# A half spectrum with mirrored rows in the first transform of a 2D FFT stage

## The chip, the cores and the metric

The kernel runs on one core of one Trainium2 chip. The metric is the device time of one execution in microseconds (us). A core has a matrix engine (TensorE, "PE" in the profile, with its weight loads as "PEld"), three engines for elementwise work (VectorE "DVE", ScalarE "ACT", GpSimd "POOL") and SyncE ("SP"), which here only issues DMAs. Each engine works through its own list of instructions in order; semaphores tie the lists together.

## The reference, cut to what matters

Thirty-two images of 128x128 pixels and 64 channels go through two layers. The change lies in the second one, in the "global mixer" that works on 32 of the channels:

```python
# layer 0:  x = x + conv3x3(quantised(|group_norm(x)|)) + b
# layer 1:  x = x + proj(concat(window_attention(g[..., :32]), global_mixer(g[..., 32:])))
def _global_mixer(x2, amp_w, amp_b, pha_w, pha_b):
    xc = x2.transpose(0, 3, 1, 2)
    fre = jnp.fft.rfft2(xc, axes=(-2, -1), norm='backward')
    amp, pha = jnp.abs(fre), jnp.angle(fre)
    amp_fea = amp * cw(amp_w) + cw(amp_b)
    pha_fea = pha * cw(pha_w) + cw(pha_b)
    real = amp_fea * jnp.cos(pha_fea) + 1e-08
    imag = amp_fea * jnp.sin(pha_fea) + 1e-08
    out = jax.lax.complex(real, imag) + 1e-08
    return jnp.abs(jnp.fft.irfft2(out, s=(h, w), axes=(-2, -1))).transpose(0, 2, 3, 1)
```

## The kernel before

**The loop.** Images are pipelined by one: a loop of 31 passes does layer 1 of image i and layer 0 of image i+1; a section ahead of the loop does layer 0 of the first image alone, one behind it layer 1 of the last. There is no scheduler: the order on each engine is the order in which the code of that engine is written (`block.tensor`, `block.scalar`, `block.vector`, `block.gpsimd`, `block.sync`), and each step waits on counting semaphores (`Signal`). PSUM holds three large tiles and two small ones, handed out in turn to the jobs of `plan_section`; a job waits until the job three places ahead of it in the list of large tiles is emptied (`slots.emptied`).

**The forward transform.** For each image, 32 channels are handled in two halves of 16 (`hf`), each half in four groups of four channels (g = 0 to 3 and 4 to 7). For a group PE first multiplies `gf` by the cosine and sine matrix `dft_h` (L592, one matmul of 256 output columns for each channel: 128 frequencies, real and imaginary); here this is called **f1**. ACT copies the result from PSUM into one of two halves of the tile `y` (L864, counted by `act_y`). PE then multiplies `y` by `dft_w_re` and `dft_w_im`, 130 columns each (L605, L606), here **f2**; ACT copies that into the planes of the spectrum (L879, here **z**). A float32 matmul shows as two PE instructions in the profile, so one f1 group is 8 of them and one f2 group is 16.

**Where it stands.** Half hf = 1 is transformed in the middle of an image's attention units, right after unit 8, in the order f1(4), f1(5), f2(4), f1(6), f2(5), f1(7), f2(6), f2(7); this is the *middle stage*. Half hf = 0 of the next image is transformed at the end of the section, where the first two attention units of the next image are prepared between the groups: f1(0), project(0) (L655, L659), f1(1), f2(0), f1(2), f2(1), scores(0) (L675), project(1), f1(3), f2(2), f2(3), maxima(0) (L684), scores(1); this is the *end stage*. Both run 32 times.

**The other engines there.** In the end stage ACT's list is y(0), the copies of project(0) (L932, L937, L944), queries(0) (L956), y(1), z(0), y(2), z(1), the copies of project(1), y(3), queries(1), z(2), z(3). VectorE does queries (L1284), value_rest (L1274, counted by `dve_v`) and row_max (L1267) of the two units. In the middle stage VectorE has nothing to do between its last work on the convolution and the elementwise work on the spectrum (L1262), which starts when all four z are there. Of the PSUM tiles, f1(2) takes the one that value_rest(0) empties, project(1) the one that z(1) empties, and f2(3) the one that value_rest(1) empties. On SyncE, `place_v(1)` (L500) waits for value_rest(1), and the loads of the image after next (L489) stand behind it.

**The inverse transform** (L624, L625) contracts over the frequencies with the matrix `inv_h`.

Of the kernel before, what the change touches and what calls it, by code (L numbers as in the profile page):

```python
# [29 lines left out]
KW = W // 2 + 1  # L30
# [47 lines left out]
def constants():  # L78

    k = np.arange(128)  # L80
    turn = np.outer(k, k) % 128

    cos = np.where(turn % 64 == 32, 0.0, np.cos(2 * np.pi * turn / 128))
    sin = np.where(turn % 64 == 0, 0.0, np.sin(2 * np.pi * turn / 128))
    kw, im = slice(0, KW), slice(1, KW - 1)
    gain = np.full((KW, 1), 2.0)
    gain[0] = gain[-1] = 1.0
    row = np.arange(128)
    f = np.float32
    out = {  # L90
        "c_ident": np.eye(128), "c_eye2": np.tile(np.eye(TOK), (1, 2)),
        "c_dft_h": np.concatenate([cos, -sin], 1),
        "c_dft_w_re": np.concatenate([cos[:, kw], -sin[:, kw]], 1),
        "c_dft_w_im": np.concatenate([sin[:, kw], cos[:, kw]], 1),
        "c_inv_h": np.concatenate([cos, sin], 1) / 128,
        "c_inv_w": np.concatenate([gain * cos[kw], -2 * sin[im]], 0) / 128,
        "c_group": (row[:, None] % C // 2 == row[None, :] % C // 2) / 4.0,
        "c_ones": np.ones((128, 128)),
        "c_head": (np.arange(2 * CA)[:, None] % CA // HC == np.arange(HEADS)[None, :]) * 1.0,
    }  # L100
    out = {n: np.ascontiguousarray(a.astype(f)) for n, a in out.items()}
    return out


def build(nc, d, out):
    B = d["x"].shape[0]
    with ExitStack() as ctx:
# [27 lines left out]
        act_gf = signal("act_gf", 16)  # L135
        pe_f1 = signal("pe_f1", 8)
        act_y = signal("act_y", 8)
        pe_f2 = signal("pe_f2", 8)
        act_z = signal("act_z", 8)
        pe_qkv = signal("pe_qkv", UNITS)  # L140
# [49 lines left out]


        ident = sb("ident", [128, 128])
        dft_h = sb("dft_h", [128, 256])
        dft_w_re = sb("dft_w_re", [128, 2 * KW])
        dft_w_im = sb("dft_w_im", [128, 2 * KW])
        inv_h = sb("inv_h", [128, 256])
# [335 lines left out]
        def _(eng):  # L532
# [8 lines left out]
            def program(i, layer1, layer0, slots):  # L541
# [43 lines left out]
                def forward(hf, img, nxt):  # L585
                    eng.wait_ge(act_gf.sem, act_gf.now(img, 8 * hf + 8))
                    for g in range(4 * hf, 4 * hf + 5):
                        if g < 4 * hf + 4:
                            eng.wait_ge(*slots.emptied(i, "f1", g, nxt))
                            p = slots.get("f1", g, nxt)  # L590
                            for c in range(4):
                                last = nc.tensor.matmul(p[:, c * 256:(c + 1) * 256], gf[:, 4 * (g % 4) + c, :],  # L592
                                                        dft_h[:, :], start=True, stop=True)
                            last.then_inc(pe_f1.sem, 1)
                        if nxt and g == 0:
                            project(0, img, 1)
                        if g == 4 * hf:
                            continue
                        eng.wait_ge(*slots.emptied(i, "f2", g - 1, nxt))
                        p = slots.get("f2", g - 1, nxt)  # L600
                        eng.wait_ge(act_y.sem, act_y.now(img, g))
                        for c in range(4):
                            o = p[:, (c // 2) * 512 + (c % 2) * 2 * KW:][:, 0:2 * KW]
                            yc = y[:, (g - 1) % 2, c * 256:(c + 1) * 256]
                            nc.tensor.matmul(o, yc[:, 0:128], dft_w_re[:, :], start=True, stop=False)  # L605
                            last = nc.tensor.matmul(o, yc[:, 128:256], dft_w_im[:, :], start=False, stop=True)  # L606
                        last.then_inc(pe_f2.sem, 1)

                        if nxt and g == 2:
                            scores(0, img, 1)  # L610
                            project(1, img, 1)
                        if nxt and g == 4:
                            maxima(0, img, 1)
                            scores(1, img, 1)
# [201 lines left out]
        def _(eng):  # L816
# [9 lines left out]
            def program(i, layer1, layer0, slots):  # L826
# [33 lines left out]
                def forward(hf, img, nxt):  # L860
                    for g in range(4 * hf, 4 * hf + 5):
                        if g < 4 * hf + 4:
                            eng.wait_ge(pe_f1.sem, pe_f1.now(img, g + 1))
                            act(y[:, g % 2, :], slots.get("f1", g, nxt)[:, :], ACT.Copy).then_inc(act_y.sem, 1)  # L864
                        if nxt and g == 0:
                            queries_values(0, img, 1)
                            keys(0, img, 1)
# [212 lines left out]
        def _(eng):  # L1080
# [22 lines left out]
            def program(i, layer1, layer0, slots):  # L1103
# [173 lines left out]
                def queries(u, img):  # L1277
# [7 lines left out]
                                               ALU.mult)  # L1285
                    last.then_inc(dve_qm.sem, 1)

                def normalise(u, s):
                    eng.wait_ge(pe_pv.sem, pe_pv.now(i, 2 * u + s + 1))
                    p = slots.get("pv", 2 * u + s)[:, 0:2 * 4 * PVS]  # L1290
# [39 lines left out]
                if layer1:  # L1330
                    for u in range(UNITS):
# [37 lines left out]
                        if u == MIDDLE:  # L1369
                            mixed(0)  # L1370
                            if layer0:
                                conv(range(1, 2))
                else:
                    input0(range(8))
                    column_means(0)
# [21 lines left out]
                    if layer0 and 1 <= j < 9:  # L1397
                        normal(j - 1)
                if layer0:
                    for u in range(2):  # L1400
                        queries(u, n)
                        value_rest(u, n, 1)
                        row_max(u, n, 1)
                if layer0:
                    assert step0.made == step0.per, ("dve_step0", step0.made)
                if layer1:
# [99 lines left out]
```

## Time and profile before

| | |
|---|---|
| device time, three runs | 11681.98, 11695.56, 11696.95 us (median 11695.56) |
| the profiled execution | 11682.45 us, its span in the trace 11680.6 us |
| busy: PE / PEld / DVE / ACT / POOL | 86% / 68% / 67% / 60% / 27% of the span |
| mean granted TensorE clock | 0.92 of full speed |
| f1 (L592), PE busy | 510.2 us |

A row of the groups gives line, engine, operation, tiles, output and input shapes, count, then busy us, the mean ns of one, and the idle time of the engine just before them with what ended it. A row of a timeline gives start, length, engine, line and count of merged instructions, and in brackets the engine's idle time before it and its releaser. A row of windows gives the stretch, its length, the busy time of each engine with its number of instructions, and the granted clock (1.00 is 2.4 GHz, 0.50 is 1.2 GHz).

### The profile page before, as it was taken

The numbers are of one execution on the slowest core, as the hardware profiler recorded it, in microseconds if no ns is written. First come the engines' busy times: TensorE is split into PE (matmuls) and PEld (weight loads), VectorE is DVE, ScalarE is ACT, GpSimd is POOL, SyncE is SP. The second block draws the span as 40 slices with busy tenths as digits, with TensorE's granted clock in tenths as the row PEclk, the third lists the DMA queues.
The fourth block names the chain that finished last, engine by engine and source line by source line (L and its number), as shares of the span: only waits on it lengthen the run. The fifth ranks groups of instructions, "written<-read, shape, count | busy, mean of one in ns | idle before, by whom it ended". The sixth has DMA issues, their size and how long they took to land.

```text
span 11680.6 us, 233170 instructions
## 1 busy us (share of the span) xinstructions
PE 9996.6 (86%) x92418; PEld 7930.8 (68%) x92418; DVE 7814.1 (67%) x11209; ACT 6975.6 (60%) x9665; POOL 3158.1 (27%) x1551
## 2 busy tenths in 40 slices
PE   6888888888888888888888888888888888888887
PEld 4666666666666666666666766666666666666666
DVE  5677676676766766667667676676676766766665
ACT  4556665566655666556666556665566655666555
POOL 1223232232222322223223222232232222322222
PEclk8999999999999999999999999999999999999998
DMA  2101111011111111110111101111011110111101
GB/s 43 35 21 23 35 37 35 21 23 36 37 35 25 18 36 36 36 30 13 37 36 36 36 18 26 36 37 35 21 23 36 37 35 21 23 36 37 36 21 21
DMA packets 1695777, 354.70 MB, mean 30 GB/s; under 512 B 1626000, under 2 KB 1629072, under 8 KB 1694608
## 3 DMA queue, kind: packets, MB, share of 16 engines
q1 hardware_dynamic: 1620880, 204.15, 11.5%
q10 hardware_dynamic: 73728, 134.25, 3.0%
q8 instruction: 821, 13.45, 0.5%
q14 instruction: 348, 2.85, 0.1%
HBM read 136.87 MB, written 134.22 MB: 23 GB/s over the span
## 4 chain that ended last, share of the span: by engine, by line
issue 38%; PE 29%; POOL 13%; DVE 12%; ACT 7%; ACTq 1%; SPq 1%; DMA 0%; POOLq 0%; DVEq 0%
POOL pr L1440 8%; PE large L728 6%; PE large L802 4%; DVE qm L1284 2%; PE large L592 2%; PE large L655 2%; PE large L719 2%; PE large L675 2%; PE large L659 1%; DVE g L1327 1%; PE large L732 1%; PE large L582 1%; PE small L699 1%; PE large L558 1%; ACT pr L1009 1%
## 5 line engine op out<-in xcount | busy, mean ns | idle before, releaser
L1440 POOL TENSOR_TENSOR pr<-pr 128x1024 bf16<-128x1024 f32 x1024 | 2023.9, 1976 | 6345.2 <-ACT pr L1009 6325.0
L728 PE MATMUL large<-qm,ks 128*128 128x256 f32 x8192 | 2911.6, 457 | 116.9 <-issue 110.6
L1009 ACT ACTIVATE pr<-large 128x1024 f32<-128x1024 f32 x1024 | 1048.7, 1024 | 1239.8 <-PE large L732 1227.1
L675 PE MATMUL large<-ks,qm 128*128 128x128 bf16 x8192 | 741.5, 259 | 954.7 <-ACT qm L956 579.0
L728 PEld LDWEIGHTS large<-qm,ks 128*128 128x128 f32 x8192 | 1447.2, 221 | 134.1 <-issue 133.4
L1284 DVE TENSOR_SCALAR qm<-qs,head 64x512 f32<-64x512 f32 x1024 | 919.8, 936 | 905.4 <-PE large L732 521.6
L1267 DVE TENSOR_REDUCE mx<-large 128x16 f32<-128x1024 f32 x1024 | 1205.6, 1219 | 451.3 <-PE large L675 439.1
L732 PEld LDWEIGHTS large<-mt,pick 128*128 128x128 bf16 x8192 | 874.2, 107 | 744.3 <-issue 186.6
L675 PEld LDWEIGHTS large<-ks,qm 128*128 128x128 bf16 x8192 | 641.4, 116 | 987.8 <-issue 986.5
L732 PE MATMUL large<-mt,pick 128*128 128x128 bf16 x8192 | 1215.4, 233 | 0.0
L571 PE MATMUL large<-qp,conv_w 128*128 128x512 bf16 x4608 | 1043.4, 380 | 14.7 <-DVE qp L1188 14.7
L944 ACT ACTIVATE ks<-large,b_k 32x512 f32<-32x512 f32 x1024 | 697.7, 681 | 577.0 <-PE large L732 568.3
L699 PE MATMUL small<-vt,pr 128*128 128x34 bf16 x32768 | 981.3, 178 | 29.0 <-POOL pr L1440 27.7
L699 PEld LDWEIGHTS small<-vt,pr 128*128 128x128 bf16 x32768 | 951.1, 97 | 50.7 <-issue 36.6
L971 ACT ACTIVATE cat<-small,b_v 64x256 f32<-64x256 f32 x1024 | 476.9, 466 | 583.3 <-PE small L709 576.1
L571 PEld LDWEIGHTS large<-qp,conv_w 128*128 128x128 bf16 x4608 | 441.4, 97 | 511.6 <-issue 18.1
L1262 DVE TENSOR_SCALAR planes<-planes 128x1040 int32<-128x1040 int32 x320 | 226.8, 726 | 710.8 <-ACT planes L879 641.5
L956 ACT ACTIVATE qm<-qs,head 64x512 f32<-64x512 f32 x1024 | 683.4, 714 | 12.9
L932 ACT ACTIVATE qs<-large,b_q 64x512 f32<-64x512 f32 x512 | 348.8, 681 | 563.7 <-PE large L659 562.3
L1166 DVE BATCH_NORM_STATS2 bn<-xt 128x6 f32<-128x512 f32 x1024 | 646.7, 682 | 50.9 <-ACT xt L837 42.1
L1195 DVE SCALAR_TENSOR_TENSOR xt<-large,conv_step,xt 128x1024 f32<-128x1024 f32 x256 | 327.1, 1278 | 465.5 <-PE large L571 464.5
L1298 DVE TENSOR_TENSOR y<-small,rz 64x128 f32<-64x128 f32 x2048 | 589.5, 288 | 49.4
(138 smaller groups left out, 19128.1 us busy)
## 6 DMA issues: line engine op xcount, KB each, us to landing
gfo<-x SPq DMA_DIRECT2D x512, 256.0 KB, 4.1
out<-planes ACTq DMA_DIRECT2D x512, 256.0 KB, 2.2
vt<-vs SPq DMA_DIRECT2D x2048, 32.0 KB, 2.9
qm<-pos_t SPq DMA_DIRECT2D x16, 64.0 KB
ks<-c_eye SPq DMA_DIRECT2D x16, 32.0 KB
xt<-L_conv_W SPq DMA_DIRECT2D x2, 144.0 KB
dft_h<-c_dft_h SPq DMA_DIRECT2D x1, 128.0 KB
inv_h<-c_inv_h SPq DMA_DIRECT2D x1, 128.0 KB
```

Source lines behind the costliest of these rows:

```text
L571: last = nc.tensor.matmul(p[:, k * 512:(k + 1) * 512], conv_w[:, t, :], qp[:, w0:w0 + 4, t // 3:t // 3 + H], start=t == 0, stop=t == 8)
L675: last = nc.tensor.matmul(p[:, (2 * a + hp) * 128:(2 * a + hp + 1) * 128], q_hi, k_hi, start=True, stop=True)
L699: last = nc.tensor.matmul(o, words[:, part::2], vt[:, u % 2, vpart, 4 * s + a, :, 17 * hp:17 * hp + 17], start=(part, vpart) == (1, 0), st ...
L728: nc.tensor.matmul(o, ks[:, u % 2, 4 * s + a, :], qm[:, u % 2, 4 * s + a, :], start=True, stop=False)
L732: last = nc.tensor.matmul(o[:, hp * 128:(hp + 1) * 128], pick[:, m * TOK:(m + 2) * TOK], mt[:, u % 2, :], start=False, stop=hp == 1)
L944: last = act(tokens(ks[s * CA:(s + 1) * CA, u % 2, :, s * TOK:(s + 1) * TOK]), windows(p[64 + s * CA:64 + (s + 1) * CA, 0:512]), ACT.Identity,
L956: last = act(qm[0:64, u % 2, :, h * TOK:(h + 1) * TOK], q, ACT.Copy, scale=head[:, h:h + 1])
L1009: act(pr[:, s, :, :], slots.get("st", 2 * u + s)[:, :].rearrange("p (a n) -> p a n", a=4), ACT.Exp)\
L1166: last = v.bn_stats(bn[:, 2 * j + k, :], chunk(xt, j)[:, k * 512:(k + 1) * 512])
L1267: v.tensor_reduce(mx[:, u % 2, s * 16:(s + 1) * 16], slots.get("sm", 2 * u + s, nxt)[:, :].rearrange("p (n j) -> p n j", j=TOK), AX.X, ALU ...
L1284: last = v.tensor_scalar(qm[0:64, u % 2, :, h * TOK:(h + 1) * TOK], q, head[:, h:h + 1], None, ALU.mult)
L1440: eng.tensor_tensor(w.bitcast(bf16)[:, 0::2], w, w.bitcast(bf16)[:, 1::2], ALU.subtract)\
```

## The change

The input of the first transform is real, so the rows of frequencies 65 to 127 are the conjugates of those of 63 to 1. The change has PE compute frequencies 0 to 64 alone: `dft_h` has 2 x 65 columns in place of 256, and four channels' results of 130 columns lie in PSUM as those of f2 do. ACT copies 2 x 65 of each channel into the first 65 places of each 128 of `y` (128x520 in place of 128x1024). VectorE then fills the other 63 places with two instructions for each group (`mirror`): a copy of the real part and a negated copy of the imaginary part, both from places 1 to 63, in rising order. Place 65+n so holds frequency 127-n, and the rows of `inv_h` are put into that order. PE's f2 waits for the mirror (`dve_y`) in place of the copy (`act_y`).

```diff
-        "c_dft_h": np.concatenate([cos, -sin], 1),
+        "c_dft_h": np.concatenate([cos[:, kw], -sin[:, kw]], 1),
...
-        "c_inv_h": np.concatenate([cos, sin], 1) / 128,
+        "c_inv_h": np.concatenate([cos, sin], 1)[order] / 128,
...
-                                last = nc.tensor.matmul(p[:, c * 256:(c + 1) * 256], gf[:, 4 * (g % 4) + c, :],
-                                                        dft_h[:, :], start=True, stop=True)
+                                o = p[:, (c // 2) * 512 + (c % 2) * 2 * KW:][:, 0:2 * KW]
+                                last = nc.tensor.matmul(o, gf[:, 4 * (g % 4) + c, :], dft_h[:, :], start=True, stop=True)
...
-                        eng.wait_ge(act_y.sem, act_y.now(img, g))
+                        eng.wait_ge(dve_y.sem, dve_y.now(img, g))
...
-                            act(y[:, g % 2, :], slots.get("f1", g, nxt)[:, :], ACT.Copy).then_inc(act_y.sem, 1)
+                            v = slots.get("f1", g, nxt)[:, :].rearrange("p (b n) -> p b n", b=2)[:, :, 0:4 * KW]
+                            o = y[:, g % 2, :].rearrange("p (b m k) -> p b m k", b=2, m=4)[:, :, :, 0:KW]
+                            act(o, v.rearrange("p b (m k) -> p b m k", m=4), ACT.Copy).then_inc(act_y.sem, 1)
...
+                def mirror(g, img):
+
+                    eng.wait_ge(act_y.sem, act_y.now(img, g + 1))
+                    yc = y[:, g % 2, :].rearrange("p (c r k) -> p c r k", c=4, r=2)
+                    v.tensor_copy(yc[:, :, 0, KW:128], yc[:, :, 0, 1:KW - 1])
+                    v.tensor_scalar(yc[:, :, 1, KW:128], yc[:, :, 1, 1:KW - 1], -1.0, None, ALU.mult)\
+                     .then_inc(dve_y.sem, 1)
...
+                            for g in range(4, 8):
+                                mirror(g, i)
...
-                    for u in range(2):
-                        queries(u, n)
-                        value_rest(u, n, 1)
-                        row_max(u, n, 1)
+                    mirror(0, n)
+                    queries(0, n)
+                    value_rest(0, n, 1)
+                    mirror(1, n)
+                    mirror(2, n)
+                    row_max(0, n, 1)
+                    queries(1, n)
+                    mirror(3, n)
+                    value_rest(1, n, 1)
+                    row_max(1, n, 1)
```

VectorE's list at the end stage before (`qm<-qs` is queries, `vs<-large` value_rest, `mx<-large` row_max; the square brackets name the semaphores waited for):

```order
L1284 TENSOR_SCALAR qm<-qs,head 64x8x64 [waits act_qv]
L1284 TENSOR_SCALAR qm<-qs,head 64x8x64
L1274 TENSOR_TENSOR vs<-large,vs 128x256 [waits act_k]
L1266 ISA
L1267 TENSOR_REDUCE mx<-large 128x16 [waits pe_sm]
L1266 REGISTER_ALU
L1267 TENSOR_REDUCE mx<-large 128x16 [waits pe_sm]
L1281 REGISTER_ALU
L1284 TENSOR_SCALAR qm<-qs,head 64x8x64 [waits act_qv]
L1284 TENSOR_SCALAR qm<-qs,head 64x8x64
L1274 TENSOR_TENSOR vs<-large,vs 128x256 [waits act_k]
```

And the same place now, from queries(0) to value_rest(1), where L1296 and L1297 are the mirror and the old steps have moved down a few lines:

```order
L1288 TENSOR_SCALAR qm<-qs,head 64x8x64 [waits act_qv]
L1288 TENSOR_SCALAR qm<-qs,head 64x8x64
L1278 TENSOR_TENSOR vs<-large,vs 128x256 [waits act_k]
L1296 COPY y<-y 128x4x63 [waits act_y]
L1297 TENSOR_SCALAR y<-y 128x4x63
L1296 COPY y<-y 128x4x63 [waits act_y]
L1297 TENSOR_SCALAR y<-y 128x4x63
...
L1288 TENSOR_SCALAR qm<-qs,head 64x8x64 [waits act_qv]
L1288 TENSOR_SCALAR qm<-qs,head 64x8x64
L1296 COPY y<-y 128x4x63 [waits act_y]
L1297 TENSOR_SCALAR y<-y 128x4x63
L1278 TENSOR_TENSOR vs<-large,vs 128x256 [waits act_k]
```

The mirrors of groups 1 and 2 now stand ahead of row_max(0), and that of group 3 between queries(1) and value_rest(1); that of group 0 stands ahead of all of them.

## Rows read from the trace of the kernel before

**Rows 1.** The page, busy time of each engine and its share of the span.
```profile
PE 9996.6 (86%) x92418; PEld 7930.8 (68%) x92418; DVE 7814.1 (67%) x11209; ACT 6975.6 (60%) x9665; POOL 3158.1 (27%) x1551
```

**Rows 2.** The page, the chain that ended last, shares by engine.
```profile
issue 38%; PE 29%; POOL 13%; DVE 12%; ACT 7%; ACTq 1%; SPq 1%; DMA 0%; POOLq 0%; DVEq 0%
```

**Rows 3.** Groups by line and shape, whole run (columns as told above).
```profile
L592 PE MATMUL large<-dft_h,gfo 128*128 128x256 f32 x2048 | 510.2, 396 | 98.4 <-ACT gfo L856 98.4
...
L864 ACT ACTIVATE y<-large 128x1024 f32<-128x1024 f32 x256 | 262.0, 1024 | 249.0 <-PE large L592 247.5
...
L879 ACT ACTIVATE planes<-large 128x260 f32<-128x260 f32 x512 | 169.3, 383 | 143.3 <-PE large L606 143.3
```

**Rows 4.** Timeline of the first middle stage (start us, us, engine, instruction, idle).
```profile
343.02 3.72 PE L592 MATMUL large<-dft_h,gfo 128*128 128x256 f32 x16 [0.76 <-ACT gfo L856]
345.05 1.02 ACT L864 ACTIVATE y<-large 128x1024 f32<-128x1024 f32 x1 [2.15 <-PE large L592]
346.58 0.39 PE L605 MATMUL large<-dft_w_re,y 128*128 128x130 f32 x2
...
348.36 1.89 PE L592 MATMUL large<-dft_h,gfo 128*128 128x256 f32 x8
...
357.18 0.59 PE L728 MATMUL large<-qm,ks 128*128 128x256 f32 x2
```

**Rows 5.** Source views of two VectorE lines: count, min/median/max ns, first and last start.
```profile
L1151 DVE TENSOR_SCALAR st<-st x64: 152/154/155, 87.6 to 11304.7; 128x1 f32<-128x1 f32 x64
...
L1254 DVE TENSOR_SCALAR planes<-planes x64: 670/677/2416, 286.0 to 11626.7; 128x1008 f32<-128x1008 f32 x64
```

**Rows 6.** Timelines of POOL alone: its first work behind a middle and an end stage.
```profile
360.69 2.40 POOL L1454 TENSOR_TENSOR planes<-planes 128x1040 f32<-128x1040 f32 x1 [52.18 <-ACT planes L983]
...
540.30 1.90 POOL L1440 TENSOR_TENSOR pr<-pr 128x1024 bf16<-128x1024 f32 x1 [82.92 <-ACT pr L1009]
```

**Rows 7.** Timeline of the first end stage in the loop.
```profile
510.36 1.99 PE L592 MATMUL large<-dft_h,gfo 128*128 128x256 f32 x8 [2.37 <-ACT gfo L856]
512.19 1.02 PE L655 MATMUL large<-g,w_qk 128*128 128x512 f32 x2
...
515.07 0.87 DVE L1284 TENSOR_SCALAR qm<-qs,head 64x512 f32<-64x512 f32 x2 [9.17 <-ACT vs L937]
...
516.46 0.42 DVE L1274 TENSOR_TENSOR vs<-large,vs 128x256 bf16<-128x256 f32 x1 [0.53 <-ACT ks L944]
...
517.81 1.02 ACT L864 ACTIVATE y<-large 128x1024 f32<-128x1024 f32 x1
...
519.18 0.39 PE L605 MATMUL large<-dft_w_re,y 128*128 128x130 f32 x2
...
521.89 1.12 PE L655 MATMUL large<-g,w_qk 128*128 128x512 f32 x2
...
526.26 1.02 ACT L864 ACTIVATE y<-large 128x1024 f32<-128x1024 f32 x1
526.26 0.43 DVE L1274 TENSOR_TENSOR vs<-large,vs 128x256 bf16<-128x256 f32 x1 [0.52 <-ACT ks L944]
...
527.43 0.46 PE L605 MATMUL large<-dft_w_re,y 128*128 128x130 f32 x2
```

**Rows 8.** Timeline at the loop's edge behind that stage.
```profile
534.21 1.22 PE L728 MATMUL large<-qm,ks 128*128 128x256 f32 x2 [3.73 <-issue]
```

**Rows 9.** Windows, PE and PEld on L592 alone, from the start of two end stages.
```profile
510.36:513.96 3.60, 2.07 (x9) 1.56 (x10) 1.00 0.06 22
871.67:875.27 3.60, 3.60 (x8) 2.52 (x8) 0.50 0.06 22
```

**Rows 10.** Windows of all engines, between middle stages: two single images, then thirty.
```profile
2148.50:2513.67 365.17, 314.88 (x2889) 249.46 (x2889) 247.14 (x350) 217.96 (x302) 97.81 (x48) 0.92 0.15 30
5410.28:5768.69 358.41, 310.76 (x2889) 247.18 (x2889) 241.70 (x350) 217.96 (x302) 100.26 (x48) 0.92 0.15 31
343.02:11178.81 10835.79, 9357.54 (x86640) 7423.99 (x86641) 7335.95 (x10500) 6539.06 (x9060) 2955.25 (x1440) 0.92 0.15 30
```

More of the change, by code:

```diff
@@ L88, in constants @@
     row = np.arange(128)
+    order = np.concatenate([np.arange(KW), np.arange(127, KW - 1, -1)])
     f = np.float32
@@ L137, in build @@
         act_y = signal("act_y", 8)
+        dve_y = signal("dve_y", 8)
         pe_f2 = signal("pe_f2", 8)
@@ L192, in build @@
         ident = sb("ident", [128, 128])
-        dft_h = sb("dft_h", [128, 256])
+        dft_h = sb("dft_h", [128, 2 * KW])
         dft_w_re = sb("dft_w_re", [128, 2 * KW])
```

## Prediction

> **What bounds the kernel now.** I began with the busy shares: PE has 86% of the span, DVE 67%, ACT 60% [rows 1]. The chain of waits spreads the end over all of them (PE 29%, POOL 13%, DVE 12%, ACT 7%, and 38% that no wait explains) [rows 2], so no engine bounds the whole, and a saved microsecond counts only in a stage where its engine ends last. The groups by line size the target: f1 keeps PE busy for 510.2 us and its copies ACT for 262.0 [rows 3]. Then the two stages in which f1 stands, in order of time.
>
> In the middle stage PE never pauses from 343.02 to 357.18 [rows 4]: 14.16 us for four f1 and four f2 groups, and the next attention unit (L728) follows without a gap. The other 31 look the same. This stage is bound by PE. In the end stage PE is just as full up to f2(1) at 519.18, but from 521.89 it goes by ACT: f2(3) starts at 527.43, right behind the end of y(3) at 526.26 + 1.02 = 527.28 [rows 7]. Here a shorter matmul helps only as far as ACT's chain moves with it.
>
> **Prices.** *f1.* The f2 group that starts at 346.58 is 16 PE instructions of 130 columns and ends its issue at 348.36 [rows 4]: 0.111 us each. f1 becomes the same shape, so 8 x 0.111 = 0.89 us for a group. Before, of the stage's 14.16 us the four f2 groups take 7.12 and the first two f1 groups, up to 346.58, 3.56, which leaves 1.74 for each of the other two; the first has 0.08 of start-up. So 1.82 becomes 0.98 and 1.74 becomes 0.89. *The copy a* has 520 elements. ACT's copy takes 0.383 us for 260 and 1.024 for 1024 elements [rows 3]; the line through them gives 0.60. Its bounds are these two rows; I take 0.60, since the runs of 65 are those of the 260 row. *The mirror m* is two DVE instructions of 4 x 63 elements in SBUF. A 128x1 instruction takes 0.154 us, and L1254, which moves 16 x 63 elements out of places 1 to 63, 0.677 [rows 5]; the line gives 0.284 for 252, so 0.57 the pair. Two queries in a row (0.87 [rows 7]) show that pairs overlap little; I take m = 0.55, with bounds of 2 x 0.154 = 0.31 and 2 x 0.677 = 1.35. L1254 also shows 2.416 us at worst; POOL is then at work, but in both stages it is idle, for 52.18 and 82.92 us [rows 6]. *Hops.* ACT to DVE 0.04, DVE or ACT to PE 0.14 (527.28 to 527.43).
>
> **Middle stage.** Before, y(4) starts 345.05 - 343.02 = 2.03 us after f1(4). Its last f1 instruction starts 7 x 0.105 us earlier and is 0.10 shorter, so 1.19. Then 0.04 + a + m + 0.14: f2(4) starts at 2.52. PE is through f1(5) at 0.98 + 0.89 = 1.87 and now waits 0.65 us, which it never did. From there PE is full again: f2(4) 1.78, f1(6) 0.89, f2(5) 1.78, f1(7) 0.89, f2(6) and f2(7) 3.56, in all 8.90, so the stage ends at 11.42 in place of 14.16. The later mirrors hide behind f2 groups: y(7) can start 0.2 us behind f1(7), and is mirrored 0.2 + 0.04 + 1.15 + 0.14 = 1.53 behind it, while f2(6) takes 1.78; the cover is 0.25. DVE has nothing else there. Gain 14.16 - 11.42 = 2.74, at 32 stages 87.7 us. All that follows in the image (the copies z, DVE's spectrum work, POOL, the V loads on SP) hangs on PE and z here, so it moves with them.
>
> **End stage.** f1(0) lets project(0) start 0.84 earlier, and with it ACT's copies, queries(0) and y(1): 517.81 becomes 516.97. y(1) ends at 517.57, its mirror at 518.16, f2(1) starts at 518.30 in place of 519.18: 0.88 gained, with PE waiting some 1.2 us for it. (f1(2) ahead of it waits for value_rest(0), which ends at 516.46 + 0.42 - 0.84 = 516.04; it costs nothing, as f1(2) is through by 517.1.) project(1), which waits for z(1), moves from 521.89 to 521.01 and y(3) from 526.26 to 525.38. y(3) ends at 525.98; mirror(3) is done at 526.57; and value_rest(1), which stood ready at 526.26 before, is now queued behind that mirror and ends at 526.57 + 0.45 = 527.02. f2(3) needs both and starts at 527.16 in place of 527.43. Of 0.88 only 0.27 is left, and PE waits 1.7 us ahead of f2(3). 32 x 0.27 = 8.6 us. Also queued behind mirrors on DVE: row_max(0), behind mirror(2), whose y(2) is there by 518.9, so the mirror is done by 519.5, ahead of the scores (520.7). SP's place_v(1) and the loads behind it start 0.3 later; PE asks for those loads only after its restart at the loop's edge, which costs it 3.73 us anyway [rows 8], so I price this at nothing; without that cover it would be 0.3 x 31 = 9 us.
>
> **Starts at the low clock.** 12 of the 32 end stages start with f1(0) at a granted 0.50 (1.2 GHz), as the second of the two window rows; the other 20 look like the first [rows 9]. There a group of f1 takes some 3.6 us and would take 1.8, so ACT's chain gains 0.8 more: 12 x 0.8 = 9.6 us.
>
> The rest is free: the constants are loaded once, the inverse's rows are only reordered, ACT's instructions keep their number, and DVE's 512 new ones lie where it waits.
>
> **Sum.** 87.7 + 8.6 + 9.6 = 106 us. Against the profiled execution's own 11682.45 that gives 11576.5; the median of the runs is 13 us above that one. I say 11580.
>
> With x = a + m the middle stage gains 3.89 - x and the end stage 2.57 - 2x, until at x = 1.4 the cover of the last mirror is gone too. The lower bounds (x = 0.69) give 3.20 + 1.19, so 140 + 10 = 150 us less: 11532. With the upper ones (x = 2.37) the middle stage keeps 1.52 - 0.97 = 0.55 and the end stage loses 2.17: 11682 + 52 - 10 = about 11724.
>
> **The rivals.** *The clock takes another course.* From one middle stage to the next two images with the same 2889 PE instructions took 365.17 and 358.41 us, both at a mean granted 0.92 [rows 10]; an image comes out some us longer or shorter by where its stretches at 0.50 fall, and a stage that is 2.7 us shorter shifts all of them. Against the mean image of 10835.79 / 30 = 361.2 us [rows 10] the best is 2.8 shorter, the worst 4.0 longer. If half of that befalls every image in one direction, the result is 106 + 45 = 151 us gained, 11530 (chance 0.12), or 106 - 62 = 44, 11640 (0.15).
>
> *The new gaps bring the low clock on.* PE now waits 1.2 and 1.7 us in an end stage that ran through. The gap of 2.37 ahead of f1(0) was followed by the low clock in 12 of 32 cases, and the 3.73 at the loop's edge by L728 at 1.22 us in place of 0.59 [rows 4, 8, 9]; the 0.76 ahead of the middle stage was not [rows 4]. If 1.7 does it, f2(3) and what follows cost about 1.8 us more, 31 times, 56 us: 11632. The Trainium skill ("TensorE: Matmul & The Clock Gate", Part 1) says that the low clock is the default and that activity releases it, which speaks against a change that takes work from PE and puts waits in; by that rule the trace agrees for the longer gaps. I give it 0.10, since 1.7 is shorter than both gaps that did it.
>
> *The mirror's chain eats the gain, and the kernel is slower.* y, the mirror's two instructions and value_rest(1) now stand in a row ahead of f2(3) and of the first f2 of each middle stage. With the formulas above the sum turns at x = 2.0, that is if the copy stays at 1.02 and each mirror instruction takes 0.5; at x = 2.37 the time is 11724. For it: short strided runs, and DVE's 2.416 us at worst. Against it: L1254 has the same runs, and POOL is idle. 0.04.
>
> *f1 doesn't get shorter*, if loading the weights bounds a matmul of 130 columns. f2 loads weights of the same size and keeps 0.111 us, so this is out.
>
> **How the numbers follow.** The forecast (11580, give or take 35) has 0.59, the clock's two courses 0.12 and 0.15, the new gaps 0.10, the slower chain 0.04. The range that leaves out about 2 in 10 goes from 11520 to 11645: it holds the forecast with x from 0.7 to 1.5 and most of the three clock cases. A measurement of this kernel can tell some 0.2%, 23 us. Faster by more than that (below 11672) covers all but the slow chain and the far end of the clock cases: 0.91; within it 0.05; slower 0.04.
>
> **What would show it.** Right, if in the later trace an f1 group takes 0.9 us of PE, the copy 0.6 and the mirror's pair 0.55; if the middle stage lasts 11.4 us with one PE wait of 0.6 for DVE ahead of f2(4) and none later; if f2(3) starts 16.8 us behind f1(0) in place of 17.07, with PE idle 1.7 us ahead of it for DVE; and if the granted clock stays at 1.00 through that gap. Wrong, if the instructions are so and the images are still not 3.3 us shorter on average: then the time is given back behind the stages, by the clock.

## The result, and the profile after

| | before | after |
|---|---|---|
| device time, median of four runs | 11692.55 us | 11510.31 us (11502.15 to 11524.78) |
| ratio, 95% interval | | 0.9847 (0.983 to 0.9864) |
| profiled execution | 11682.45 us | 11512.85 us |
| mean granted TensorE clock | 0.920 | 0.925 |

The kernel is 182 us faster by the medians and 169.6 by the profiled executions; 106 were forecast, and 11510 lies below the range of 11520 to 11645.

The page of the kernel after, busy time by engine and, further down, the chain that ended last. They answer to [rows 1, 2]: PE lost 256 us of busy time, and the chain spreads as it did. DVE's busy time rose by only 22 us, though the mirrors alone come to 74.8 + 72.8 us less the overlap within each pair, so the rest of its work took some 100 us less.

```profile
PE 9741.0 (85%) x92418; PEld 7723.3 (67%) x92418; DVE 7835.8 (68%) x11721; ACT 6868.7 (60%) x9665; POOL 3141.7 (27%) x1551
...
issue 37%; PE 27%; POOL 13%; DVE 11%; ACT 9%; SPq 2%; DMA 1%; ACTq 1%; POOLq 0%; DVEq 0%
```

Groups by line and shape, whole run (columns as in [rows 3]); f1 is L595 now, the copy y L868, the mirror L1296 and L1297.

```profile
L595 PE MATMUL large<-dft_h,gfo 128*128 128x130 f32 x2048 | 296.0, 293 | 103.9 <-ACT gfo L858 100.2 <-DVE vs L1278 3.7
...
L868 ACT ACTIVATE y<-large 128x520 f32<-128x520 f32 x256 | 157.3, 614 | 121.5 <-PE large L595 119.9
L1296 DVE COPY y<-y 128x252 f32<-128x252 f32 x256 | 74.8, 292 | 715.6 <-ACT y L868 715.6
L1297 DVE TENSOR_SCALAR y<-y 128x252 f32<-128x252 f32 x256 | 72.8, 284 | 0.0
```

The first middle stage, all engines (it answers to [rows 4]).

```profile
346.31 2.05 PE L595 MATMUL large<-dft_h,gfo 128*128 128x130 f32 x16 [0.76 <-ACT gfo L858]
347.50 0.61 ACT L868 ACTIVATE y<-large 128x520 f32<-128x520 f32 x1 [1.32 <-PE large L595]
348.14 0.29 DVE L1296 COPY y<-y 128x252 f32<-128x252 f32 x1 [6.79 <-ACT y L868]
348.35 0.28 DVE L1297 TENSOR_SCALAR y<-y 128x252 f32<-128x252 f32 x1
...
348.69 0.49 PE L607 MATMUL large<-dft_w_re,y 128*128 128x130 f32 x2 [0.33 <-DVE y L1297]
...
357.73 0.59 PE L730 MATMUL large<-qm,ks 128*128 128x256 f32 x2
```

It lasts 357.73 - 346.31 = 11.42 us, and the other 31 last the same to within 0.07 us. PE waits once, for the mirror ahead of f2(4), and not again. The copy takes 0.61 us and the mirror's second instruction ends 348.35 + 0.28 - 348.14 = 0.49 us behind the start of its first.

An end stage at the full clock (it answers to [rows 7]): f1(0); y(1), its mirror, f2(1); y(3), its mirror, value_rest(1), f2(3).

```profile
861.68 1.16 PE L595 MATMUL large<-dft_h,gfo 128*128 128x130 f32 x8 [2.37 <-ACT gfo L858]
...
868.30 0.61 ACT L868 ACTIVATE y<-large 128x520 f32<-128x520 f32 x1
...
869.16 0.28 DVE L1297 TENSOR_SCALAR y<-y 128x252 f32<-128x252 f32 x1
...
869.59 0.46 PE L607 MATMUL large<-dft_w_re,y 128*128 128x130 f32 x2 [0.99 <-DVE y L1297]
...
876.74 0.61 ACT L868 ACTIVATE y<-large 128x520 f32<-128x520 f32 x1
877.39 0.29 DVE L1296 COPY y<-y 128x252 f32<-128x252 f32 x1 [1.16 <-ACT y L868]
877.59 0.28 DVE L1297 TENSOR_SCALAR y<-y 128x252 f32<-128x252 f32 x1
877.79 0.42 DVE L1278 TENSOR_TENSOR vs<-large,vs 128x256 bf16<-128x256 f32 x1
878.27 0.49 PE L607 MATMUL large<-dft_w_re,y 128*128 128x130 f32 x2 [1.20 <-DVE vs L1278]
```

f2(1) starts 7.91 us behind f1(0) and f2(3) 16.59. PE's new gaps are 0.99 and 1.20 us.

So the stages do what was forecast. To find the rest I cut 30 images of each trace at five points: the first f1 of the middle stage, the first attention matmul (L730) behind it, f1(0) of the end stage, the last PE instruction of the end stage, and PE's restart behind the loop's edge. Mean us per image:

| | middle stage | half image behind it | end stage | loop's edge | half image ahead of the next | sum |
|---|---|---|---|---|---|---|
| before | 14.15 | 152.66 | 21.33 | 3.69 | 169.37 | 361.19 |
| after | 11.42 | 150.63 | 20.68 | 2.80 | 170.14 | 355.67 |
| difference, 30 images | -82 | -61 | -19 | -27 | +23 | -166 |
| forecast, 30 images | -82 | 0 | -17 | 0 | 0 | -99 |

The remaining 4 us lie in the first and the last image. The two stages were forecast to within 3 us. The loop's edge and the half image that follows it nearly cancel. The whole surprise is the half image behind the middle stage, in which no instruction was changed: units 9 to 15 and the layer's tail take 2.0 us less on average. In the kernel before its 31 passes take 150.6 to 154.0 us; in the kernel after, 9 take 148.3 to 148.8, 9 take 149.7 to 150.2 and 13 take 152.2 to 153.2.

Windows show what sets these lengths. First one such half image of the kernel before, whole, then its stretches from 0 to 25, from 25 to 55 and from 105 to 130 us (stretch, its length, busy us and instructions of PE, PEld, DVE, ACT and POOL, granted clock, DMA share, GB/s).

```profile
718.79:871.67 152.88, 135.12 (x1223) 99.73 (x1221) 116.87 (x155) 82.28 (x111) 45.99 (x22) 0.95 0.12 32
718.79:743.79 25.00, 23.25 (x201) 15.84 (x200) 20.00 (x18) 18.15 (x26) 11.67 (x6) 1.00 0.06 7
743.79:773.79 30.00, 27.45 (x283) 20.17 (x282) 29.15 (x36) 16.71 (x26) 11.31 (x6) 0.94 0.09 10
...
823.79:848.79 25.00, 20.21 (x118) 15.72 (x117) 17.04 (x28) 13.37 (x14) 0.00 (x0) 0.86 0.05 20
```

The same windows in two half images of the kernel after.

```profile
4272.10:4424.97 152.87, 135.12 (x1222) 99.76 (x1220) 116.41 (x155) 82.20 (x111) 46.02 (x22) 0.95 0.11 32
4272.10:4297.10 25.00, 23.25 (x201) 15.83 (x200) 19.56 (x18) 18.16 (x26) 11.68 (x6) 1.00 0.05 7
4297.10:4327.10 30.00, 27.45 (x283) 20.19 (x282) 29.15 (x36) 16.70 (x26) 11.32 (x6) 0.94 0.08 10
...
4377.10:4402.10 25.00, 20.20 (x118) 15.74 (x117) 17.05 (x28) 13.36 (x14) 0.00 (x0) 0.86 0.05 20
...
2846.24:2994.55 148.31, 132.82 (x1222) 97.86 (x1220) 111.57 (x155) 82.22 (x111) 45.73 (x22) 0.96 0.12 33
2846.24:2871.24 25.00, 23.26 (x194) 16.09 (x193) 19.48 (x23) 16.58 (x25) 11.49 (x5) 0.93 0.05 7
2871.24:2901.24 30.00, 30.00 (x319) 21.22 (x317) 27.87 (x37) 20.89 (x31) 12.16 (x6) 1.00 0.08 10
...
2951.24:2976.24 25.00, 19.59 (x107) 13.56 (x106) 15.71 (x24) 13.49 (x13) 0.00 (x0) 0.93 0.12 42
```

The half image at 4272.10 is that of the old kernel over again: the clock falls in the same windows, each window holds the same 201, 283 and 118 matmuls, and the length is the same to 0.01 us. So the changed code by itself does not make this half shorter. In the one at 2846.24 the low clock comes in the first 25 us (0.93 in place of 1.00), which costs 7 matmuls (194 for 201), and the next 30 us run at the full clock, which brings 36 (319 for 283); PE is busy for all 30.00 us there and for 27.45 in the others. It ends 4.56 us earlier. The places of the low stretches differ from one length to the next, and the kernel after meets places that its forerunner never met.

The clock is not alone in this. DVE's same 155 instructions keep it busy for 116.41 us in the half image at 4272.10 and for 111.57 in the one at 2846.24; over the 30 half images the mean is 115.63 us before and 112.87 after. Up to 14.8 us these two half images run alike on every engine, to within 0.06 us. Then the clock falls in the second alone, as the next 3 us of each show:

```profile
4286.90:4289.90 3.00, 3.00 (x48) 2.57 (x47) 2.92 (x7) 0.94 (x1) 0.00 (x0) 1.00 0.02 5
...
2861.04:2864.04 3.00, 3.00 (x13) 2.18 (x12) 2.92 (x7) 0.00 (x0) 0.00 (x0) 0.50 0.02 5
```

PE gets through 13 matmuls there in place of 48. ACT waits for PE and POOL for ACT, so POOL's next L1460 starts 19.62 us into the half image in place of 17.96, and DVE's L1224 no longer starts beside it:

```profile
4290.06 1.90 POOL L1460 TENSOR_TENSOR pr<-pr 128x1024 bf16<-128x1024 f32 x1 [6.06 <-ACT pr L1013]
4290.71 1.80 DVE L1224 TENSOR_SCALAR planes<-planes 128x1040 f32<-128x1040 f32 x1
...
2864.84 0.70 DVE L1224 TENSOR_SCALAR planes<-planes 128x1040 f32<-128x1040 f32 x1
2865.86 2.72 POOL L1460 TENSOR_TENSOR pr<-pr 128x1024 bf16<-128x1024 f32 x1 [7.73 <-ACT pr L1013]
```

L1224 takes 0.70 us in place of 1.80 and L1225 behind it 1.24 in place of 2.85, which puts DVE 2.7 us ahead. Nor does the clock always differ first. The half images at 2136.06 (149.74 us) and 7829.48 (152.34 us) run alike, low stretches included, up to 92.3 us, where POOL's L1460 and DVE's L1258 start within 0.02 us of each other:

```profile
2228.32 2.45 POOL L1460 TENSOR_TENSOR pr<-pr 128x1024 bf16<-128x1024 f32 x1 [0.63 <-ACT pr L1013]
2228.34 0.68 DVE L1258 TENSOR_SCALAR planes<-planes 128x1008 f32<-128x1008 f32 x1
...
7921.76 1.90 POOL L1460 TENSOR_TENSOR pr<-pr 128x1024 bf16<-128x1024 f32 x1 [0.63 <-ACT pr L1013]
7921.78 2.42 DVE L1258 TENSOR_SCALAR planes<-planes 128x1008 f32<-128x1008 f32 x1
```

In the first POOL's instruction takes 2.45 us and DVE's 0.68, in the second 1.90 and 2.42, and the second half image ends 2.6 us later. So the length goes with where the clock falls and with which DVE instructions meet one of POOL; how the 2.0 us are shared between the two is not shown.

### The profile page after: what moved, and what is told of

The parts are those of the page before. It is cut to its first block, busy times and chain, and to the rows that moved or that the text cites. A ratio compares the mean times of both kernels' runs of the same rounds, so it can differ in the third digit from the quotient of the medians.

```text
span 11511.0 us, 233714 instructions
## 1 busy us (share of the span) xinstructions
PE 9741.0 (85%) x92418; PEld 7723.3 (67%) x92418; DVE 7835.8 (68%) x11721; ACT 6868.7 (60%) x9665; POOL 3141.7 (27%) x1551
## 3 DMA queue, kind: packets, MB, share of 16 engines
q14 instruction: 349, 2.86, 0.1%
## 4 chain that ended last, share of the span: by engine, by line
issue 37%; PE 27%; POOL 13%; DVE 11%; ACT 9%; SPq 2%; DMA 1%; ACTq 1%; POOLq 0%; DVEq 0%
POOL pr L1460 7%; PE large L730 6%; PE large L804 4%; PE large L573 2%; PE large L657 2%; PE large L721 2%; PE large L661 2%; ACT ks L948 1%; PE large L677 1%; DVE g L1339 1%; PE small L701 1%; DVE qm L1288 1%; PE large L734 1%; PE large L584 1%; DMA gfo<-x 1%
## 5 line engine op out<-in xcount | busy, mean ns | idle before, releaser
L1460 POOL TENSOR_TENSOR pr<-pr 128x1024 bf16<-128x1024 f32 x1024 | 2017.9, 1971 | 6302.1 <-ACT pr L1013 6283.1
L730 PE MATMUL large<-qm,ks 128*128 128x256 f32 x8192 | 2887.3, 454 | 91.2 <-issue 84.0
L730 PEld LDWEIGHTS large<-qm,ks 128*128 128x128 f32 x8192 | 1433.4, 219 | 106.1 <-issue 105.9
L1288 DVE TENSOR_SCALAR qm<-qs,head 64x512 f32<-64x512 f32 x1024 | 812.1, 831 | 694.1 <-PE large L734 560.5
L661 PEld LDWEIGHTS large<-w_v,y 128*128 128x128 f32 x3584 | 471.6, 192 | 215.6 <-issue 215.6
```

The lines of the kernel that those rows point to most:

```text
L661: last = nc.tensor.matmul(p[:, 512 + 64 * t:512 + 64 * (t + 1)], win[:, 128 * t:128 * t + 128], w_v[:, :], start=True, stop=True)
L730: nc.tensor.matmul(o, ks[:, u % 2, 4 * s + a, :], qm[:, u % 2, 4 * s + a, :], start=True, stop=False)
L1288: last = v.tensor_scalar(qm[0:64, u % 2, :, h * TOK:(h + 1) * TOK], q, head[:, h:h + 1], None, ALU.mult)
L1460: eng.tensor_tensor(w.bitcast(bf16)[:, 0::2], w, w.bitcast(bf16)[:, 1::2], ALU.subtract)\
```

## The experiments

Theory 1: the missing 63 us come from where the low clock falls in the half image behind a middle stage that has another length. Theory 2: the changed code, or the new order of DVE and ACT, makes that half shorter. Theory 3 came up on the way: more PE work in the stage keeps the clock up. The runs show whether that half follows the timing of the work; they do not tell the clock's part in it from that of DVE and POOL. In all that follows the means are over 30 images, cut as above; each ratio is to runs of the kernel before on the same chip, whose medians went from 11658.96 to 11686.24 us.

| kernel | middle stage | half image behind | end stage | loop's edge | half image ahead | ratio (95%) |
|---|---|---|---|---|---|---|
| old code, 6 channel pairs left out | 11.96 | 149.03 | 21.63 | 3.50 | 168.97 | 0.9827 (0.9803 to 0.985) |
| old code, 4 left out | 12.85 | 151.82 | 20.87 | 3.23 | 168.95 | 0.9914 (0.9889 to 0.994) |
| old code, 2 left out | 13.26 | 152.22 | 21.33 | 3.85 | 169.06 | 0.9958 (0.9942 to 0.9973) |
| change in the middle stage only | 11.48 | 150.85 | 20.96 | 3.21 | 169.43 | 0.9858 (0.9836 to 0.9879) |
| change in the end stage only | 14.15 | 152.86 | 20.22 | 2.79 | 169.29 | 0.9952 (0.9935 to 0.997) |
| after, 2 pairs repeated | 12.31 | 148.68 | 19.84 | 2.80 | 170.10 | 0.979 (0.9769 to 0.9811) |
| after, 4 repeated | 13.21 | 153.46 | 20.08 | 3.15 | 168.51 | 0.9953 (0.9936 to 0.9969) |
| after, 6 repeated | 14.10 | 152.11 | 20.67 | 3.14 | 168.72 | 0.9961 (0.9949 to 0.9973) |
| after, first mirror delayed | 12.21 | 148.27 | 20.56 | 2.86 | 170.27 | 0.9805 (0.9789 to 0.9822) |
| after, end stage reordered | 11.42 | 151.56 | 19.21 | 3.58 | 168.67 | 0.9809 (0.9792 to 0.9825) |
| the same, 2 pairs repeated | 12.31 | 149.41 | 18.34 | 3.21 | 169.06 | 0.9768 (0.9751 to 0.9784) |

**The stage made as long as it was.** In the changed kernel PE repeats six channel pairs at the end of each middle stage.

```diff
+                        if g == 8:
+                            for r in range(6):
+                                nc.tensor.matmul(o, yc[:, 0:128], dft_w_re[:, :], start=True, stop=False)
+                                last = nc.tensor.matmul(o, yc[:, 128:256], dft_w_im[:, :], start=False, stop=True)
                         last.then_inc(pe_f2.sem, 1)
```

> The changed kernel with six channel pairs of the last f2 group of each middle stage computed once more (6 x 0.445 us of PE, the result as before). Middle stage 14.09 us, as long as before the change, with f1, copy and mirror still those of the change. Theory 1 (the missing 63 us come from where the stretches at the low clock fall in the half image behind a middle stage that is 2.7 us shorter): that half image is back at about 152.7 us and the time at 11510 + 32 x (2.67 + 2.0) = about 11660. Theory 2 (the changed code or the new order of DVE and ACT makes that half image shorter): it stays at 150.6 us and the time is 11510 + 85 = 11595.

11617.07 us, where before took 11660.55. The half image is back at 152.11, 1.5 of the 2.0 us, with all of the changed code in place. That is against theory 2. The ratio of 0.9961 lies between the two forecasts (11660 would be 0.997, 11595 would be 0.992), nearer to theory 1.

**The old code with less PE work.** No f1, copy, mirror or order is touched.

```diff
+                            if g > 5 and c > 1:
+                                continue
                             yc = y[:, (g - 1) % 2, c * 256:(c + 1) * 256]
```

> The kernel before, whose three last f2 groups of each middle stage leave out channels 2 and 3 (six channel pairs of 0.445 us), so its result is wrong and no instruction outside f2 differs from before. The middle stage becomes 14.15 - 2.67 = 11.48 us, nearly the 11.42 of the changed kernel, without a mirror, without a shorter f1 and with the end stage and its order as they were. Theory 1 (the missing 63 us come from where the stretches at the low clock fall in the half image behind a middle stage that is 2.7 us shorter): the way from the middle stage to the end stage falls from 152.7 to about 150.6 us here too, and the time is 11692 - 32 x (2.67 + 2.0) = about 11543, a ratio of 0.987. Theory 2 (the changed code or the new order of DVE and ACT makes that half image shorter): it stays at 152.7, and the time is 11692 - 85 = 11607, a ratio of 0.993.

11495.72 us, 190 less than before on the same chip. The stage got only 2.2 us shorter (PE now waits for ACT's y), yet the half image behind it lost 3.6. Theory 2 falls: the half image gets shorter without any of the change.

**One stage at a time.** The other stage computes 128 frequencies as before, into the new order of columns, and waits for `act_y`.

> The change in the middle stage alone: the end stage computes all 128 frequencies again (columns in the new order, no mirror, old order of DVE). Middle stage 11.42, end stage as before (21.33 us on average). If the middle stage alone brings the unforeseen gain behind it (theory 1): 11692 - 32 x (2.73 + 2.0) = 11541, a ratio of 0.987. If the gain behind it comes with the end stage's new order: 11692 - 87 = 11605, 0.9925.

11521.18 us: the middle stage alone carries the unforeseen gain (150.85).

> The change in the end stage alone: the middle stage computes all 128 frequencies again (14.15 us, no mirror). My steps give 8.6 + 9.6 = 18 us, with nothing at the loop's edge: 11674, a ratio of 0.9985. If the loop's edge keeps the 0.89 us that it lost in the changed kernel and the image behind it does not give them back: 11692 - 30 x (0.64 + 0.89) = 11646, 0.996. Theory 1: the half image behind the middle stage stays at 152.7 us; theory 2, with the end stage's order as the cause: 150.6 and another 63 us less.

11631.67 us, a ratio of 0.9952 in place of my 0.9985, or of 0.996 with the gain at the loop's edge kept. The half image stays at 152.86, as it should. The end stage gains 1.1 us in place of 0.6, since fewer of the 32 (5 for 12) start f1(0) at the low clock. The loop's edge keeps its gain of 0.9.

**Two pairs repeated.** As above, with `range(2)`.

> The changed kernel with two channel pairs of the last f2 group of each middle stage computed once more (2 x 0.445 us of PE, the result as before). Middle stage 11.42 + 0.89 = 12.31 us. Theory 2 (lasting gain of the changed code): the half image behind it stays at 150.6 us, time 11510 + 32 x 0.89 = 11539, a ratio to before of 0.987. Theory 1 (places of the low clock): the half image takes another length, between the 150.6 of 11.42 and the 152.7 of 14.15, and not in proportion; time anywhere from 11539 to 11602, 0.987 to 0.992.

11446.94 us: 64 channel pairs more than the changed kernel, and 63 us faster than it. The half image fell to 148.68 and 29 of 31 now take 148.0 to 148.8; two end stages in place of 15 start at the low clock. Both theories, as I had put them, made this kernel slower than the changed one; of the two only theory 1 can be kept, with a wider span.

**A wait in place of the work.** Does the repeated work hold the clock up, or does only the later start count?

```diff
                     eng.wait_ge(act_y.sem, act_y.now(img, g + 1))
+                    if g == 4:
+                        v.tensor_reduce(st[:, 15:16], gf[:, 0:11, 0:64], AX.XY, ALU.max)
```

> The changed kernel with one more DVE instruction (a maximum over 704 elements, some 0.88 us) ahead of the first mirror of each middle stage. PE has no more work than in the changed kernel, it only waits 0.33 + 0.88 us ahead of f2(4); the stage takes 12.3 us, as with two repeated channel pairs. So far the half image behind the middle stage took 150.63 us behind a stage of 11.42, 149.03 behind 11.96, 148.68 behind 12.31 and 152.11 behind 14.10. Theory 1 (its length depends on the length of the stage alone, whatever fills it): about 148.7 us, and the time is about 11447, a ratio to before of 0.979. Theory 3 (the repeated matmuls themselves keep the clock up): without them the half image is at 150.6 or longer, and the time is 11510 + 32 x 0.88 = 11538, 0.987.

11459.37 us, ratio 0.9805. The timeline of a middle stage and the window of the half image behind it:

```profile
705.18 2.05 PE L595 MATMUL large<-dft_h,gfo 128*128 128x130 f32 x16 [0.76 <-ACT gfo L858]
...
707.01 0.89 DVE L1296 TENSOR_REDUCE st<-gfo 128x1 f32<-128x704 f32 x1 [6.79 <-ACT y L868]
...
708.35 0.49 PE L607 MATMUL large<-dft_w_re,y 128*128 128x130 f32 x2 [1.13 <-DVE y L1299]
```

```profile
717.39:865.57 148.18, 132.60 (x1222) 97.86 (x1221) 111.83 (x155) 82.27 (x111) 45.87 (x22) 0.97 0.12 33
```

PE idles 1.13 us ahead of f2(4) and does no more work than in the changed kernel, and 30 of 31 half images take 148.1 to 148.7. An added wait made the kernel some 50 us faster. Theory 3 is not needed. With the repeated pairs the same length stands, here one of that kernel:

```profile
353.48:501.66 148.18, 132.64 (x1222) 97.90 (x1220) 111.46 (x155) 82.28 (x111) 45.79 (x22) 0.97 0.12 33
```

**Four pairs repeated.**

> The changed kernel with four channel pairs of the last f2 group of each middle stage computed once more, middle stage 13.20 us. So far the half image behind the middle stage took 150.63 us behind a stage of 11.42, 149.03 behind 11.96, 148.68 behind 12.31 and 152.11 behind 14.10. Theory 1 (its length depends on the length of the stage alone, whatever work fills it): between 148.7 and 152.1, by the straight line 150.4, and a time of about 11447 + 32 x (0.89 + 1.7) = 11530, a ratio to before of 0.986. Theory 3 (the repeated matmuls themselves keep the clock up, so more of them help more, until something else sets in): the half image stays at 148.7 or below and the time is about 11447 + 28 = 11475, 0.982.

11601.87 us, 0.9953: 0.89 us more of PE work in each middle stage than with two pairs cost 1.6% of the time. The half image went to 153.46, longer than ever before; theory 3 is out, and theory 1's straight line to 150.4 was wrong too. The curve goes 150.6, 148.3, 148.7, 153.5, 152.1 at 11.4, 12.2, 12.3, 13.2 and 14.1 us.

**Is it the old code's curve as well?** The skip of the run with six pairs, with `g == 6`, then with `g in (6, 7)`.

> The kernel before, whose f2(5) in each middle stage leaves out channels 2 and 3 (two channel pairs of 0.445 us; the result is wrong). Middle stage 14.15 - 0.89 = 13.26 us. By the work alone the time is 11692 - 32 x 0.89 = 11663, a ratio of 0.9976. Theory 1 (the half image behind it follows the stage's length in the old code as in the changed one): that half image is some 0.8 us longer than in the kernel before, 153.5 as behind 13.20, and the 28 us less work bring nothing: 11692 - 28 + 26 = 11690, a ratio of 1.000.

> The same with f2(5) and f2(6) (four channel pairs). Middle stage 12.37 us. By the work alone 11692 - 57 = 11635, a ratio of 0.995. Theory 1: the half image behind it takes about 148.7 us as behind 12.31, 4.0 less than before: 11692 - 32 x (1.78 + 4.0) = 11507, a ratio of 0.984.

With two pairs left out 11634.62 us, 0.9958, for which theory 1 had said 1.000 and the work alone 0.9976: a miss of theory 1 as I put it. The half image took 152.22, not 153.5; its passes are the same kinds as elsewhere (9 of 148.3, 3 of 150.8 to 150.9, 19 of 153.5 to 154.7), in other shares. With four left out it was 11579.11 us, 0.9914, where theory 1 had said 0.984 and the work alone 0.995. The stage came to 12.85 and not to 12.37, as PE then waits for y(7); the half image's 151.82 lies near the line between 148.68 at 12.31 and 153.46 at 13.21, so this run does not test what it was made for. What stands: a few lengths come back in every kernel, old or changed. What does not: that the stage's length alone says how often each comes; the rest of the image takes part.

**The end stage in another order.** ACT makes y(1) ahead of queries(0), and DVE value_rest(1) ahead of mirror(3).

```diff
+                        if nxt and g == 1:
                             queries(0, img)
...
-                    mirror(3, n)
                     value_rest(1, n, 1)
+                    mirror(3, n)
```

> The changed kernel with two moves in the end stage: ACT makes y(1) ahead of queries(0), and DVE does value_rest(1) ahead of mirror(3). f2(1) no longer waits for the mirror (1.23 us earlier), f2(3) starts 1.48 us earlier, 15.1 behind f1(0). By the work alone 11510 - 32 x 1.48 = 11463, a ratio of 0.981. Theory 1: the clock comes on top of it, with either sign, up to the size seen so far: 11400 to 11530.

11460.58 us, ratio 0.9809, where the work alone had said 0.981. The timeline of an end stage:

```profile
858.74 1.16 PE L595 MATMUL large<-dft_h,gfo 128*128 128x130 f32 x8 [2.37 <-ACT gfo L858]
...
865.50 0.39 PE L607 MATMUL large<-dft_w_re,y 128*128 128x130 f32 x2
...
873.86 0.46 PE L607 MATMUL large<-dft_w_re,y 128*128 128x130 f32 x2 [0.96 <-DVE y L1298]
```

f2(1) starts 6.76 us behind f1(0), without a wait, and f2(3) 15.12 (15.1 forecast). The half images around it changed by +0.9 and -1.5 us, the loop's edge by +0.8: they cancel here, by luck as far as these runs tell.

> Both: the two moves in the end stage, and the two repeated channel pairs in the middle stage. The moves alone brought 11510 to 11460, the repeated pairs alone to 11447. If the two gains add up: 11447 - 47 = 11400, a ratio of 0.975. If the shorter end stage shifts the low clock's stretches behind the next middle stage too (theory 1), the gain of the repeated pairs need not hold: up to 0.98.

11392.24 us, where before took 11658.96: 0.9768, the fastest of all. Against the changed kernel with two pairs the end stage gains 1.5 us, and the rest of the image gives back 0.1 (0.7 and 0.4 lost, 1.0 gained). By the profiled executions this is 43 us, most of what the new order brought alone; by the ratios some 26 us are left, and as the intervals of 0.9768 and 0.979 overlap, that the gains add up is not shown.

## Why the prediction was wrong

**The prices held.** The first f1 group takes 1.00 us for 0.98 (project(0) starts at 862.68), the copy 0.61 for 0.60. The mirror's pair is 0.49 for 0.55: its second instruction starts 0.21 us behind the first, which takes 0.29, and so runs beside it. The Trainium skill ("VectorE: DVE Perf Modes", "Two Vector instructions with no wait between them") gives conditions in which a Vector instruction is held until earlier ones have finished; the second of the pair meets none of them by the page. The starts at 348.14 and 348.35 agree.

**The middle stage** lasts 11.42 us as forecast, to the digit, though by errors that cancel: f2(4) starts at 2.38 and not 2.52, and from there to the stage's end it is 357.73 - 348.69 = 9.04 us and not 8.90.

**The end stage**: 7.91 for 7.94 at f2(1), 16.59 for 16.80 at f2(3). value_rest(1) starts 0.40 us behind the mirror's first instruction, not 0.55: the pair's overlap again. In all it is 0.64 us per image for 0.57, which is luck in part: a stage at the full clock went from 20.12 to 19.67 us, 0.45 in place of 0.27, while 15 of the 32 and not 12 started at the low clock.

**The new gaps** did not bring the low clock on; they are 0.99 and 1.20 us, though, and not the 1.2 and 1.7 of the forecast, so what a gap of 1.7 does is not shown. The windows from the end of the first gap to that of the second, and from there on, run at 1.00 (the last figure but two):

```profile
869.59:878.27 8.68, 7.48 (x67) 6.78 (x67) 4.55 (x9) 4.86 (x10) 0.00 (x0) 1.00 0.08 10
878.27:882.00 3.73, 3.08 (x33) 2.87 (x33) 1.08 (x1) 1.79 (x6) 0.00 (x0) 1.00 0.24 33
```

In none of the 32 end stages does the clock fall between 1.5 us behind f1(0) and the stage's end. The Trainium skill ("TensorE: Matmul & The Clock Gate", Part 1) has the rule that activity releases the clock, which spoke against added waits. At 1.0 to 1.2 us no run here shows a loss by it, and the kernel with the longest wait in the middle stage, 1.13 us, is faster than the one with 0.33.

**The loop's edge**, priced at nothing: the sum was nearly right, the reason is not borne out. I had said that SP's later loads hide behind PE's restart. PE's idle time ahead of its first attention matmul (L728 before, L730 after) and PE's waits for the pixels ahead of the transposes (L558, L560), from the source views of PE, us and times. Before, L728 and then L558:

```profile
  issue: 110.6, 30
```

```profile
  DMA gfo<-x: 68.1, 66
```

After, L730 and then L560:

```profile
  issue: 84.0, 30
```

```profile
  DMA gfo<-x: 92.9, 86
```

The restart comes 26.6 us earlier in all, and 24.8 us more are waited for the loads. With value_rest(1) early again (the reordered end stage) the two are back at 107.3 and 75.9. That would fit loads that cost PE something, but other runs do not: with four and with six pairs repeated value_rest(1) comes as late as in the changed kernel and the waits are 73.9 and 70.3 us, and with the reordered end stage and two pairs it is early and they are 92.9. What the waits follow stays open, and so does why the restart is shorter.

**The step that failed** is the one in the middle stage that let "all that follows in the image" move with PE, at an unchanged length, with the clock held back for a rival. The half image behind the stage was put at no change, and got 2.0 us shorter on average, 61 us over 30 images. The rival, "the clock takes another course", named the right mark (images shorter or longer than the work says) and part of the mechanism, and its better case was 11530. It left out DVE and POOL: [rows 5] had L1254 at 0.677 us in the median and 2.416 at worst, and I used that for the mirror alone. And it was mis-sized in two ways. I took its reach from the old trace, where the best image is 2.8 us below the mean, and then half of it, 45 us. But the old trace shows only the places that the old kernel meets: the 148.3 to 148.8 us that 9 half images of the new one take stand nowhere in it, and its shortest is 150.58. What befell was 61 us. Second, I gave each direction a small chance against 0.59 for no change at all, when a stage that gets 2.7 us shorter moves every image. Of the eleven kernels in the table of experiments three kept that half image within 0.6 us of the old mean: those with a middle stage of 13.26, 14.10 and 14.15 us.

What decides where the low stretches fall, and which DVE instructions meet POOL, is not settled by these runs: what moved them was any change of when the work comes, by more work, by less or by a wait.

## What to carry to other kernels

Where the granted clock goes up and down inside a repeated stretch, and DVE and POOL run beside each other there, the same instructions have several lengths (here 147.9 to 155.3 us over all kernels), and an edit of a few us chooses anew among them; price an edit by its own stage, and put the spread over lengths that the old trace need not contain on top, on both sides. Before an edit is judged by the total, run it with some waits of about 1 us added: here a wait that grew by 0.80 us was worth 50 us, and four repeated pairs in place of two cost 1.6%, about what the edit itself had brought. And on engines that work in order, put first what the next engine waits for: one item of 1.33 us moved back and one of 0.42 us moved ahead brought the 50 us that the rows had promised.

## What the runs showed that I had not expected

More PE work made the kernel faster: 0.89 us more in each of 32 middle stages, 63 us less in all. An idle wait of the same size did nearly the same (51 us). Half images of old and changed kernels agree to 0.01 us in length, and in the number of matmuls of the windows shown, when the clock falls in the same windows. And two instructions of DVE and POOL that start 0.02 us apart can make half images that differ by 2.6 us.
